# Causal attention: the diagonal units of each 512-query window interleaved with its full units

**Trace summary.** The page is one execution under the profiler, slowest core; times in us unless marked ns, Lnnn a source line. Parts: engine busy times, 40 slices in busy tenths (PEclk is TensorE's granted clock), DMA queues, the critical chain, the costliest instruction groups (busy, mean ns, idle before and its releaser), DMA issues. The chain is left out here.

```text
span 1194.4 us, 35820 instructions
## 1 busy us (share of the span) xinstructions
PE 1025.4 (86%) x14800; PEld 499.2 (42%) x14800; DVE 880.5 (74%) x2392; ACT 724.6 (61%) x947; POOL 317.4 (27%) x466
## 2 busy tenths in 40 slices
PE   4548487887999999999999999999999999986293
PEld 2337233332444543544444444444454353463172
DVE  5416356778999999999999999999999990064143
ACT  4435354343776777767767767777777779615261
POOL 2730766221111210311210212211121121134645
PEclk9769699897999999999999999999999999998697
DMA  9464276235330320331220142041033000064352
GB/s 339 149 202 151 77 228 223 101 117 156 78 151 5 87 59 7 85 80 24 71 77 8 41 102 47 16 105 34 5 89 79 22 13 13 7 191 145 113 171 75
DMA packets 88783, 111.78 MB, mean 94 GB/s; under 512 B 30895, under 2 KB 72901, under 8 KB 88334
## 3 DMA queue, kind: packets, MB, share of 16 engines
q1 hardware_dynamic: 80256, 91.26, 25.9%
q0 software_dynamic: 6144, 16.28, 4.0%
q10 hardware_dynamic: 2220, 1.96, 0.6%
HBM read 58.56 MB, written 47.33 MB: 89 GB/s over the span
## 5 line engine op out<-in xcount | busy, mean ns | idle before, releaser
L1113 ACT ACTIVATE at_e<-at_s 128x1024 f32<-128x1024 f32 (+3 forms) x640 | 538.0, 895 | 206.1 <-PE at_s L1267 205.9
L594 DVE TENSOR_REDUCE pm<-at_b 128x1 f32<-128x512 f32 x714 | 469.0, 686 | 27.4 <-PE at_b L583 25.4
L583 PE MATMUL at_b<-k,q 96*32 96x512 bf16 (+3 forms) x4704 | 382.2, 352 | 14.4 <-DVE pm L595 5.0
L1267 PE MATMUL at_s<-q,k 99*32 99x512 bf16 (+3 forms) x5120 | 351.3, 348 | 4.8 <-ACT at_e L1113 3.4
L1240 PE MATMUL at_o<-at_e,v 128*32 128x512 f32 (+3 forms) x2560 | 298.6, 529 | 0.0
L1088 POOL TENSOR_SCALAR_AFFINE_SELECT at_e<-at_e 128x256 f32<-128x256 f32 x256 | 102.5, 406 | 595.2 <-ACT at_e L1113 592.1
L583 PEld LDWEIGHTS at_b<-k,q 96*32 96x32 bf16 x4704 | 130.9, 95 | 255.5 <-DVE pm L594 116.8
L595 DVE CUSTOM_DVE_ANT_0 at_junk<-at_b,maskneg 128x128 bf16<-128x128 f32 (+1 forms) x462 | 220.7, 485 | 17.3 <-issue 13.1
L1267 PEld LDWEIGHTS at_s<-q,k 99*32 99x32 bf16 x5120 | 137.8, 97 | 121.8 <-ACT at_e L1113 39.2
L1240 PEld LDWEIGHTS at_o<-at_e,v 128*32 128x32 f32 x2560 | 81.1, 110 | 43.2 <-ACT osb L1104 4.4
L405 POOL DMA_INDIRECT slots<-X,slot x64 | 62.7, 980 | 46.6 <-DVE slot L362 19.0
(11 more groups left out here) (118 smaller groups left out, 792.1 us busy)
## 6 DMA issues: line engine op xcount, KB each, us to landing
slots<-empty SPq DMA_DIRECT2D x16, 520.0 KB, 7.5
f_xe<-slots SPq DMA_DIRECT2D x14, 520.0 KB, 8.6
q_parts<-pr_parts SPq DMA_DIRECT2D x8, 768.0 KB, 3.7
q<-q_parts SPq DMA_DIRECT2D x32, 192.0 KB, 3.3
k_parts<-pr_parts SPq DMA_DIRECT2D x8, 768.0 KB, 4.9
k<-k_parts SPq DMA_DIRECT2D x32, 192.0 KB, 3.4
f_we<-w_t SPq DMA_DIRECT2D x2, 2048.0 KB, 14.3
slot_rows<-f_ye SPq DMA_DIRECT2D x16, 256.0 KB, 2.1
```

Of the source, the lines that this page charges most:

```text
L583: last = pe.matmul(bank[q:q + cols, 0:width], m.Q[s][0:ROWS, w, h, t % BT * P + q:t % BT * P + q + cols], m.K[s][0:ROWS, c, h, 0:width], s ...
L594: return nc.vector.tensor_reduce(out, bank[:, 0:width], AX.X, ALU.max)
L1113: nc.scalar.activation(ex[n % ERING][:, 2 * half:2 * half + 2, off:WIN], score[half][:, :, off:WIN], ACT.Exp).then_inc(exp_done, 1)
L1267: last = pe.matmul(score[half][k:k + COLS, h, off:WIN], K[s][:, kb // BT, hh, key:key + COLS], Q[s][:, w, hh, off:WIN], start=True, stop=True)
```

**Old kernel.**

| what | value |
|---|---|
| median of 3 runs | 1197.45 us (1195.93 to 1199.22) |
| the profiled execution's own time | 1196.15 us |
| span of its trace | 1194.4 us |
| PE busy (TensorE matmul) | 1025.4 us, 86% of the span |
| DVE busy (VectorE) | 880.5 us, 74% |
| ACT busy (ScalarE) | 724.6 us, 61% |
| POOL busy (GpSimd) | 317.4 us, 27% |

**Task.**

```python
q = q * dh ** (-0.5)
sim = jnp.einsum('bhid,bhjd->bhij', q, k)
if causal:
    sim = jnp.where(causal_mask, mask_value, sim)
m = jnp.max(sim, axis=-1, keepdims=True)
e = jnp.exp(sim - m)
num = jnp.einsum('bhij,bhjd->bhid', e, v)
den = jnp.sum(e, axis=-1, keepdims=True) + eps
out = num / den
...
x = x + 0.5 * _L0_ffn_ref(_layernorm(x), ...)
x = x + _L0_attn_ref(_layernorm(x), ...)
x = x + 0.5 * _L0_ffn_ref(_layernorm(x), ...)
```

**Modification.** One line builds the list of units in another order. In window w the 4w full units are cut into four runs of w, and one diagonal unit stands behind each run. The units themselves, their number, the first unit of each window (key block 0) and the last one (the diagonal unit with 128 queries) are the same. Window 0 has diagonal units only and keeps its order. The jobs are dealt out again over the new list by the same rule.

```diff
-UNITS = [(w, kb) for w in range(WINS) for kb in range((w + 1) * WIN // P)]
+UNITS = [(w, kb) for w in range(WINS) for d in range(BT) for kb in (*range(d * w, (d + 1) * w), w * BT + d)]
```

**Outcome.** Run time went up by 0.52%.

The change makes the kernel slower: 1201.83 us (median of 9 runs, 1199.90 to 1208.38) against 1195.93 us for the kernel before beside it (9 runs, 1195.08 to 1199.26). The ratio is 1.0052, with a 95% interval of 1.0039 to 1.0066.

A forecast was written before the change was run, and what follows sets the result against it. The prediction took TensorE to bound the attention, VectorE close behind. About 3 us from the scores and job waits and 2 us from the rows gave 1197.5 - 5 = 1192.5 us, between 1184 and 1201.

The forecast's parts named there:

- TensorE sets the time in the attention, with VectorE close behind: Attention: TensorE bounds the time; VectorE idles some 25 us of the run for a job's scores; three banks even out little.
- The matmul stream waits only 10.9 us of 720 us: Attention, 300 to 1020 us: matmuls waited 10.9 us, 8.3 for VectorE to free a job bank, 2.6 for ScalarE.
- The mix of unit and job work is more even: Attention: narrow units, which carry few jobs, move between wide ones; about 3 us go from the scores and job waits.
- The scores' waits for ScalarE shrink: Attention scores: waits fitting short units in a row, 2.6 us by the matmuls, about 17 us at most by the loads.
- The wait for the next group's maxima rows: After the early rows' transposes: 0.6 us a group, about 5 us in eight, should shrink; 2 us taken as gain.
- The way to a slower end: Diagonal units: value product waits 0.2 us for GpSimd's mask at 96 moved units, 19 us more, about 1212 us less gain.

**Why the prediction was wrong.**

I forecast 1192.5 us, faster; the kernel took 1201.83 us, just outside the range of 1184 to 1201. The step that failed is that narrow units between wide ones make the work more even, so that waiting goes. The time that TensorE lost in the attention rose from 68.0 to 73.3 us instead.

Four words for what follows. A unit is a window of 512 queries against one block of 128 keys; a narrow one has fewer queries left. A job is a small block of scores that TensorE makes beside the units, for VectorE to take row maxima from; three PSUM banks carry the jobs. A slot is what TensorE does for one unit of the list. Lost time is what lies between the ends of two steps of TensorE (scores, a job, a value product) beyond the time of their columns.

**The main cause.** The change puts units of 128 and 256 queries behind units of 512. TensorE makes a unit's value product one unit late, so the slot of a narrow unit now holds a wide product (0.86 us) and hardly any scores of its own (0.11 us twice with 128 queries). Its two jobs came close together, TensorE waited for VectorE to free a bank, and then VectorE ran dry behind the product and the next scores (1.30 us without a job). The 128-query units that end windows 2 and 3 lost 0.52 and 0.53 us after the change instead of 0.04 and 0.06, with the same jobs: 6.6 us in seven groups, more than the 5.3 us by which the attention grew (746.1 to 751.4 us). Gains elsewhere made up for part, most of it in window 2.

With the second job of the narrow units set behind the value product these two units lost 0.07 and 0.23 us, the attention took 5.0 us less, and the whole kernel 1196.34 us, the time before the change within 0.1%. In the old order the same edit made the attention 2.9 us longer. The 5.0 us are not the loss undone window by window: 4.3 us of them were won in window 2, where the net loss was 0.9 us, and only 1.8 us in window 3, where it was 4.4 us (with the old order put back in window 3 alone the attention took 746.8 us).

In window 3 a second cause stands beside it. VectorE's early split, five small operations for the next group's maxima, came to stand in a 256-query unit; set one unit later, with the transposes of its rows, it gave back 2.3 us. With both edits the attention took 744.3 us, which is the sum of the two gains, and window 3 lost 2.50 us a group, against 2.58 before the change.

A third part, 1.0 us in the last group, was moved by neither edit; it is told below with the waits for ScalarE.

Point by point:

- *TensorE sets the time in the attention, with VectorE close behind.* Right as far as it goes: of the time that TensorE lost 37.4 of 68.0 us stood at jobs before the change and 43.0 of 73.3 us after, which is all of the increase. But the two engines are coupled by three banks, and I treated what either could gain as a sum of waits, without following a single unit step by step.
- *The matmul stream waits only 10.9 us of 720 us, so little can be won or lost.* Wrong measure. From step to step TensorE lost 68.0 us in the attention before and 73.3 us after, while the waits in the matmuls' records were 11.7 and 13.7 us. The modelled ends of the matmuls cover part of a gap: ahead of the second job in the last unit of window 3 the record leaves 0.09 us (579.57 to 579.66) of 0.27 us lost. The Trainium skill (Perfetto Trace Analysis, "Identifying the Most-Contended Engine") says that the busy share of matmuls is not a good measure of how close TensorE is to its roofline. These traces agree. The windows view of window 3 in a middle group, after the change (length, then busy time of PE, PEld, DVE, ACT and POOL, granted clock, DMA):

```profile
542.91:583.18 40.27, 39.63 (x655) 16.56 (x655) 37.61 (x93) 29.02 (x34) 6.15 (x11) 1.00 0.08 21
```

  PE is busy for 39.63 of 40.27 us, and 3.1 us of that window were lost.
- *The mix of unit and job work is more even.* This step failed most clearly. It looked at a unit's scores and jobs and forgot the value product of the unit before. In the old order a narrow unit followed a narrow one, product and scores shrank together, and at the end of window 3 jobs began 0.33 us apart and the next one 0.98 us later; in the new order two began 0.60 us apart, through waiting, and the next one 1.42 us later.
- *The scores' waits for ScalarE shrink, since they belong to short units in a row.* They grew, from 3.4 to 5.3 us in the matmuls of the whole attention. The loads' 2.4 us in one stretch of 100 us, which I had taken for about 17 us at most in the 720 us, was no fair sample either: the loads waited 31.6 us there, more than half of it in the last group, which has no jobs in its late windows. Waits of TensorE's matmuls for ScalarE in the last group's window 3 (total us, times, longest), kernel before:

```profile
PE at_s L1267 <- ACT at_e L1113: 1.6, 6, 0.3
```

  And after the change:

```profile
PE at_s L1267 <- ACT at_e L1113: 2.9, 8, 0.6
```

  That group lost 1.0 us more with the change, 0.3 us in window 2 and 0.7 us in window 3; with the old order in window 3 alone the share of window 3 went (6.34 us, against 7.07 with the change and 6.35 before). My reading is that ScalarE and TensorE hand each other halves of units there, and that a narrow unit between wide ones breaks the step. No run tests that.
- *The wait for the next group's maxima rows, about 5 us in eight groups, of which 2 us would go.* Mis-sized: I took one wait of 0.6 us, seen in a stretch of 100 us, for one in each group. From 300 to 1030 us it occurs once before and not at all after. The term was worth 0.6 us.
- *The way to a slower end, a value product that waits for its mask, 19 us at 96 units.* It did not happen: in the trace after, TensorE's waits for GpSimd's masks show only in the last group (0.9 us, against 1.2 before). The sum also took too many units: 96 stand in windows 1 to 3, but the last of each window keeps its place, so 72 move. The kernel became slower in a way that I hadn't named.

The Trainium skill (Perfetto Trace Analysis, "Optimization Strategy") says that kernels whose most-contended engine changes over time may gain from interleaving those regimes. Here window 2 shows both sides: in the first eight places of its list (not the same units before and after) TensorE lost 0.36 us less after the change (3.09 instead of 3.45 us), and the 128-query unit at its end, now between wide ones, gave back 0.48 us.

What stays open: with the early split moved in the old order nothing was run, so it isn't shown that a wide unit is the better place for it in any order; and the 1.0 us of the last group have no cause shown beyond the order itself.

**What to carry to other kernels.**

When units of unequal size are reordered in a software pipeline, list the work of each slot, the stages that lag by a unit included: it is the slot, with its neighbour's late stage, that must carry evenly spaced work for the other engine. In this kernel a narrow unit next to a wide one lost little once its side work stood on both sides of the wide stage (0.07 and 0.23 us instead of 0.52 and 0.53). And judge headroom of TensorE from start to start of its steps against their columns, since a busy share of 98% hid 8% of lost time here (39.63 us busy and 3.1 us lost in 40.27 us). When an edit brings the whole time back, look where: here it won 4.3 us in the windows that had lost 0.9 us net, and 1.8 us in those that had lost 4.4.

**What the runs showed that I had not expected.**

The pattern is very regular: window 3 lost 3.09 to 3.13 us in each of seven groups after the change, 2.56 to 2.58 before, so 0.5 us in 40 can be read from one trace although the device times scatter by 4 to 8 us. And a wait can move whole: with the second job set behind the value product, 0.27 us went from the 256-query unit of window 3 and came back as 0.27 us in the unit behind it, most likely because VectorE had to get through the same split and maxima.
